# Attention stage: two groups of four heads per step, score matmuls alternating between row halves

### What does this kernel compute?

```python
q, k, v = split_heads(h @ Wq), split_heads(h @ Wk), split_heads(h @ Wv)   # h = layernorm(x), 16 batches of 128 x 512, 32 heads of 16
q, k = rope(q), rope(k)
w = softmax(q @ k.T * inv_sqrt_d + attention_mask)
a_k, a_v = split_heads(adapter @ Wk), split_heads(adapter @ Wv)           # adapter: 128 rows per batch here
a = tanh(gate) * softmax(q @ a_k.T * inv_sqrt_d)
x = x + (w @ v + a @ a_v) @ Wo
```

### What was edited?

A pass has eight steps of two groups instead of 16 of one. TensorE's score matmuls of a pair alternate between the two row halves and so between the two banks; it waits until both banks are free. Probabilities are transposed one pair behind the scores and values are read two pairs behind, two groups at a time. VectorE takes both groups of a pair in one block (add, add, maximum, maximum; for the adapter maximum, maximum, subtract, subtract). The general work, the copies and the normalisations are placed anew in the eight steps: turn-backs in steps 0 to 3, the projections in steps 1 to 5, with two (wo and av) in step 5, the stack transposes in steps 6, 7 and 7, the third of these after the transposes of the probabilities. The diff, cut ("..." stands for lines left out):

```diff
@@ -788,9 +788,11 @@
             block = part.enter_context(nc.Block())
             BS, BP, BO, BGEN = (0, 1), (2, 3), (4, 5), (6, 7)
 
-            def group(at, n, lag):
-
-                return (at(1), n - lag) if n >= lag else (at(2), n - lag + NG)
+            NU = NG // 2
+
+            def pair_of(at, u, lag):
+
+                return (at(1), u - lag) if u >= lag else (at(2), u - lag + NU)
 
             @block.sync
             def _(sp):
...
@@ -926,42 +934,47 @@
                         act.wait_ge(s_in[b0.p], b0.turn(32, 32))
                         wait(act, av_done, b0.at(1, -1))
                         nc.scalar.activation(ctxp[b0.p][0][:], ctxf[b0.p][:], ACT.Copy).then_inc(ctx_hi, 1)
-                    for n in range(NG):
-                        if n == 1 and b0:
+                    for u in range(NU):
+                        b, m = pair_of(at, u, 1)
+                        if b:
+                            exps(b, 2 * m)
+                            exps(b, 2 * m + 1)
+                        if u == 0 and b0:
                             act.wait_ge(xT_done, b0.at(1, 1))
                             wait(act, v_done, b0.at(1))
                             nc.scalar.activation(xTp[0][:].rearrange("p k t -> p (k t)"), bank[BGEN[1]][:], ACT.Copy)\
                                 .then_inc(xT_hi, 1)
-                        b, m = group(at, n, 1)
-                        if b:
-                            exps(b, m)
-                        if n % 4 == 1:
-                            b, m = group(at, n, 9)
+                        if u % 2 == 0:
+                            b, m = pair_of(at, u, 4)
                             if b:
-                                copy_oT(b, m // 4)
-                        if n == 3 and b0:
+                                copy_oT(b, m // 2)
+                        if u == 1 and b0:
                             copy_qk(b0, 0, q_done, q_out, q_rot)
+                        if u == 4 and b0:
+                            high(b0, 2, bank[BGEN[1]][:].rearrange("p (h d) -> p h d", d=HD), ak_done, ta_done, ak_hi)
...
+                        if u == 5 and b0:
                             high(b0, 0, rot[0][:], q_rot, tq_done, q_hi)
-                        if n == 9 and b0:
-                            high(b0, 2, bank[BGEN[1]][:].rearrange("p (h d) -> p h d", d=HD), ak_done, ta_done, ak_hi)
-                        if n == 10 and b0:
+                            copy_v(b0, 1, av_done, av_out)
+                        if u == 6 and b0:
                             high(b0, 1, rot[1][:], k_rot, tk_done, k_hi)
-                        if n == 11 and b0:
-                            copy_v(b0, 1, av_done, av_out)
-                        if 12 <= n < 15 and b0:
-                            copy_stack(b0, n - 12, (tq_done, tk_done, ta_done)[n - 12])
-                        b, m = group(at, n, 3)
+                            copy_stack(b0, 0, tq_done)
+                        if u == 7 and b0:
+                            copy_stack(b0, 1, tk_done)
+                        b, m = pair_of(at, u, 1)
                         if b:
-                            copy_pT(b, m)
+                            copy_pT(b, 2 * m)
+                            copy_pT(b, 2 * m + 1)
+                        if u == 7 and b0:
+                            copy_stack(b0, 2, ta_done)
                 run_steps(act, 2, step)
 
             @block.vector
...
@@ -969,27 +982,32 @@
                 dve.wait_ge(tanh_done, 1)
-                def self_max(b, n):
-                    i = n % 4
-                    dve.wait_ge(s_done, b.at(NG, n + 1))
-                    if n == 0:
+                def self_max(b, u):
+                    groups = (2 * u, 2 * u + 1)
+                    dve.wait_ge(s_done, b.at(NG, 2 * u + 2))
+                    if u == 0:
                         dve.wait_ge(s_in[b.p], b.turn(32, 32))
-                    wait(dve, t_done, b.at(NG, n - 3))
-                    nc.vector.tensor_tensor(sm4[i][:], bank[BS[n % 2]][:].rearrange("p (h k) -> p h k", h=4),
-                                            bc(amask[b.p][:].rearrange("p (a k) -> p a k", a=1), [P, 4, P]), ALU.add)\
-                        .then_inc(s_free, 1)
-                    dve.wait_ge(s_free, b.at(8, n + 1))
-                    nc.vector.tensor_reduce(mx4[i][:], sm4[i][:], AX, ALU.max).then_inc(s_max, 1)
-
-                def adapter_max(b, n):
-                    i = n % 4
-                    s = bank[BS[n % 2]][:].rearrange("p (h k) -> p h k", h=4)
-                    dve.wait_ge(s_done, b.at(NG, n + 1))
-                    wait(dve, t_done, b.at(NG, n - 3))
-                    nc.vector.tensor_reduce(mx4[i][:], s, AX, ALU.max).then_inc(s_max2, 1)
-                    dve.wait_ge(s_max2, b.at(8, n - 7))
-                    nc.vector.tensor_tensor(sm4[i][:], s, bc(mx4[i][:].rearrange("p (h a) -> p h a", a=1), [P, 4, P]),
-                                            ALU.subtract).then_inc(sub_dve, 1)
+                    for n in groups:
+                        wait(dve, t_done, b.at(NG, n - 3))
+                        nc.vector.tensor_tensor(sm4[n % 4][:], bank[BS[n % 2]][:].rearrange("p (h k) -> p h k", h=4),
+                                                bc(amask[b.p][:].rearrange("p (a k) -> p a k", a=1), [P, 4, P]), ALU.add)\
+                            .then_inc(s_free, 1)
+                    for n in groups:
+                        dve.wait_ge(s_free, b.at(8, n + 1))
+                        nc.vector.tensor_reduce(mx4[n % 4][:], sm4[n % 4][:], AX, ALU.max).then_inc(s_max, 1)
+
+                def adapter_max(b, u):
+                    groups = (2 * u, 2 * u + 1)
+                    dve.wait_ge(s_done, b.at(NG, 2 * u + 2))
+                    s = [bank[BS[e]][:].rearrange("p (h k) -> p h k", h=4) for e in range(2)]
+                    for n in groups:
+                        nc.vector.tensor_reduce(mx4[n % 4][:], s[n % 2], AX, ALU.max).then_inc(s_max2, 1)
+                    for n in groups:
+                        wait(dve, t_done, b.at(NG, n - 3))
+                        dve.wait_ge(s_max2, b.at(8, n - 7))
+                        nc.vector.tensor_tensor(sm4[n % 4][:], s[n % 2],
+                                                bc(mx4[n % 4][:].rearrange("p (h a) -> p h a", a=1), [P, 4, P]),
+                                                ALU.subtract).then_inc(sub_dve, 1)
 
...
@@ -1027,44 +1045,46 @@
                     following, b0, b1, b2 = at(0), at(1), at(2), at(3)
                     if b2:
                         ln.start(b2)
-                    for n in range(NG):
-                        if n == 1 and b0:
+                    for u in range(NU):
+                        if b1:
+                            (self_max if u < 4 else adapter_max)(b1, u)
+                        if u == 0 and b0:
                             dve.wait_ge(xT_hi, b0.at(1, 1))
                             wait(dve, v_done, b0.at(1))
...
-                        if n == 8 and b0:
-                            low(b0, 0, rot[0][:], q_hi, tq_done, q_lo)
-                        if n == 10 and b0:
-                            low(b0, 2, bank[BGEN[1]][:].rearrange("p (h d) -> p h d", d=HD), ak_hi, ta_done, ak_lo)
-                        if n == 9 and b2:
+                        if u < 4 and b2:
+                            norm(b2, u)
+                        if u == 4 and b2:
                             dve.wait_ge(otr_hi, b2.at(1, 1))
...
+                        if u == 4 and b0:
+                            low(b0, 2, bank[BGEN[1]][:].rearrange("p (h d) -> p h d", d=HD), ak_hi, ta_done, ak_lo)
+                        if u == 5 and b0:
+                            low(b0, 0, rot[0][:], q_hi, tq_done, q_lo)
...
-                        if n == 15 and b2:
-                            dve.wait_ge(p3_x, b2.at(1, 1))
-                            nc.vector.bn_stats(b2.of(stats), b2.of(x)).then_inc(p3_done, 1)
-                        if n == 13 and following:
+                        if u == 6 and b0:
+                            low(b0, 1, rot[1][:], k_hi, tk_done, k_lo)
+                        if u >= 6 and b0:
+                            copy_stack(b0, u - 6, (tq_done, tk_done)[u - 6])
+                        if u == 6 and following:
                             b = following
...
+                        if u == 7 and b2:
+                            dve.wait_ge(p3_x, b2.at(1, 1))
+                            nc.vector.bn_stats(b2.of(stats), b2.of(x)).then_inc(p3_done, 1)
+                        if u == 7 and b0:
+                            copy_stack(b0, 2, ta_done)
                 run_steps(dve, 3, step)
 
             @block.tensor
@@ -1081,22 +1101,24 @@
                         ins = nc.tensor.matmul(bank[g][:], lo[:, k, :], whi[:, k, :], start=False, stop=(k == KT - 1))
                     ins.then_inc(done, 1)
 
-                def scores(b, n):
```

(162 more changed lines are left out.)

### Where does the old version spend its time?

One profiled execution on the slowest core, in us unless ns is written; L12 is line 12 of the kernel. 1 busy time (PEld: TensorE's weight loads), 2 busy tenths in 40 slices (PEclk: granted clock), 3 DMA queues, 4 the chain that ended last, 5 costly groups with the idle time before them and its releaser, 6 DMA issues. The chain is left out here.

```text
span 1267.7 us, 25591 instructions
## 1 busy us (share of the span) xinstructions
PE 998.4 (79%) x8625; PEld 598.8 (47%) x8648; DVE 910.5 (72%) x1632; ACT 727.1 (57%) x1240; POOL 473.7 (37%) x475
## 2 busy tenths in 40 slices
PE   5660789999768999999999999999999993316450
PEld 3440344444334656555655565556555652315340
DVE  6997688888626888888888888888888884464220
ACT  3656666767426767676767676767676763103230
POOL 1108440000235534553455245524552333434653
PEclk8875899999989999999999999999999986557775
DMA  9930200000050000000000000000000001323765
GB/s 337 367 100 0 100 34 0 0 0 0 3 178 12 12 2 12 12 10 0 10 10 10 0 10 10 10 0 10 10 2 1 1 2 68 134 83 100 133 100 66
DMA packets 42454, 61.86 MB, mean 49 GB/s; under 512 B 3873, under 2 KB 22305, under 8 KB 41377
## 3 DMA queue, kind: packets, MB, share of 16 engines
q1 hardware_dynamic: 37024, 48.59, 11.1%
q0 software_dynamic: 5376, 12.59, 5.6%
HBM read 45.96 MB, written 15.20 MB: 48 GB/s over the span
## 5 line engine op out<-in xcount | busy, mean ns | idle before, releaser
L883 ACT ACTIVATE sm<-sm 128x512 f32<-128x512 f32 x256 | 160.8, 628 | 85.6 <-POOL sm L853 84.6
L888 ACT ACTIVATE pT<-bank 128x512 f32<-128x512 f32 x256 | 152.1, 594 | 62.0 <-PE bank L1118 58.5
L853 POOL TENSOR_TENSOR sm<-sm,mx 128x512 f32<-128x512 f32 x128 | 133.4, 1042 | 129.9 <-DVE mx L982 126.8
L1105 PE MATMUL bank<-ident_f,sm 128*128 128x128 f32 x1024 | 157.6, 277 | 0.3 <-ACT pT L888 0.3
L989 DVE TENSOR_REDUCE mx<-bank 128x4 f32<-128x512 f32 x128 | 88.1, 688 | 72.0 <-PE bank L1097 70.3
L1105 PEld LDWEIGHTS bank<-ident_f,sm 128*128 128x128 f32 x1024 | 119.3, 142 | 22.6 <-issue 1.2
L831 POOL TENSOR_TENSOR ctxp<-ctxf,ctxp 128x512 f16<-128x512 f32 x16 | 18.6, 1160 | 246.2 <-ACT ctxp L928 246.2
L1118 PE MATMUL bank<-pT,vaug 128*32 128x128 f32 x2048 | 109.3, 286 | 0.0
L978 DVE TENSOR_TENSOR sm<-bank,amask 128x512 f32<-128x512 f32 x128 | 87.3, 682 | 22.5 <-PE bank L1097 22.5
L1097 PE MATMUL bank<-stT,stT 64*128 64x128 f16 x1024 | 101.2, 219 | 2.4 <-DVE sm L978 1.5
L991 DVE TENSOR_TENSOR sm<-bank,mx 128x512 f32<-128x512 f32 x128 | 88.5, 691 | 4.4
(11 more groups left out here) (272 smaller groups left out, 2370.5 us busy)
## 6 DMA issues: line engine op xcount, KB each, us to landing
moe_raw<-w_dram SPq DMA_DIRECT2D x3, 1536.0 KB, 11.7
out_dram<-x SPq DMA_DIRECT2D x18, 256.0 KB, 2.3
x<-x_dram SPq DMA_DIRECT2D x16, 256.0 KB, 5.6
ctxT<-ctxT_dram SPq DMA_DIRECT2D x16, 256.0 KB, 5.5
ctxn<-ctx_dram SPq DMA_DIRECT2D x16, 256.0 KB, 5.0
raw<-ffn_gate_dram SPq DMA_DIRECT2D x4, 1024.0 KB, 9.7
raw<-ffn_up_dram SPq DMA_DIRECT2D x4, 1024.0 KB, 10.1
attn_w<-ffn_down_dram SPq DMA_DIRECT2D x4, 1024.0 KB, 7.6
```

Source lines behind the costliest of these rows:

```text
L853: nc.gpsimd.tensor_tensor(sm4[n % 4][:], sm4[n % 4][:], bc(mx4[n % 4][:].rearrange("p (h a) -> p h a", a=1), [P, 4, P]), ALU.subtract).the ...
L883: nc.scalar.activation(sm4[n % 4][:], sm4[n % 4][:], ACT.Exp).then_inc(exp_done, 1)
L888: nc.scalar.activation(pT[n % 2][:].rearrange("p h q -> p (h q)"), bank[BP[n % 2]][:], ACT.Copy)\
L1105: ins = nc.tensor.transpose(bank[BP[n % 2]][:, j * P:(j + 1) * P], sm4[n % 4][:, j, :], ident_f[:])
```

### What were the times without the change?

| what | value |
|---|---|
| median of 3 runs | 1270.78 us (1269.81 to 1271.53) |
| profiled execution | 1269.47 us, span 1267.7 us |
| whole span, busy | TensorE 79%, VectorE 72%, ScalarE 57%, GpSimd 37% |
| stretch 480 to 960 us, busy | TensorE 466.08 us (97%), VectorE 391.77 us (82%), ScalarE 332.76 us (69%), GpSimd 207.38 us (43%) |
| TensorE clock granted, 480 to 960 us | 1.00 |
| TensorE's waits, 480 to 960 us | turn-back L1126 for VectorE's o (L1004): 11.8 us in 11 waits; stack transposes L1137 for ScalarE's stT (L920): 1.8 us in 11 waits |

### What did the forecast say?

TensorE, busy 97% of the stretch, was taken to set the pace. New waits 6.0 less old waits 1.2 less saving 3.6 gave +1.2 us a batch, about +17 us in 15 periods: 1288 us, range 1255 to 1320.

### What happened to the run time?

The edit cost 3.0% of the run time.

The changed kernel takes 1308.53 us (1306.72 to 1310.13) against 1271.15 us before: 1.0298 times as long, 95% interval 1.0284 to 1.0312, which is +37.4 us. The profiled execution's span is 1306.4 us. The profile puts the loss into the self-attention loop.

What follows compares the result with a forecast made beforehand.

Steps and rivals of the forecast that it cites:

- TensorE's waits at the end of a batch: End of a batch: TensorE waits about 4.3 us for VectorE, and 0.4 us more for the last stack copy.
- sum of what comes: New TensorE waits at the end and start of a batch: 6.0 us, against about 1.2 us of waits before.
- the wait for the last stack copy: End of a batch: TensorE waits 0.4 us more for the last stack copy.
- The saving: TensorE's score matmuls and changes of work, pair by pair: 0.45 us a pair less, 3.6 us a batch.
- fewer changes of work: TensorE, each pair of groups: fewer changes between kinds of work save an estimated 0.15 us a pair.
- The waits behind VectorE's block: TensorE waits behind VectorE's four operations: about 4.3 us at a batch's end, 1.3 us at its start (second turn-back).
- The sum per batch: Self-attention loop, each batch: new waits 6.0 less old waits 1.2 less saving 3.6 us, net +1.2 us.
- The strongest way to the other side: Batch ends and starts: new waits overlap, half show, 3.6 us saved against 1.8 us, about 1244 us; faster had chance 0.28.

### Why was the prediction right in direction and too small?

The forecast was slower by 17 us, to 1288 us with 1320 us as the upper end; the kernel became slower by 37 us, 1308.5 us. The main cause is the one forecast, TensorE's waits at the end of a batch in the order by pairs. They account for about 2.1 of the 3.0%: with the loop only moved to another place in TensorE's code the kernel still took 1293.7 us, against 1268.3 us for the kernel before run beside it, and with one copy put earlier besides, on VectorE or on ScalarE, it took 1270.0 or 1266.7 us. What failed is the forecast's sum of what comes. It put nothing on the jump back of the loop, where instruction packets and longer stands cost the other 0.9%, about 11 us. It put nothing on the clock, which fell at most batch ends, about 3 us. And it put the wait for the last stack copy at 0.4 us, which measured 1.96 us.

- **The saving, forecast 0.45 us a pair and 3.6 us a batch: right in kind, somewhat small.** A pair's scores, transposes and value reads fell from 2.42 to 1.88 us, 8 x 0.54 = 4.3 us a batch; over whole batches at full clock TensorE's busy time fell from 40.96 to 36.78 us, 4.2 us. The scores fell from 0.64 to 0.33 us, and transposes and value reads together by 0.23 us, where the forecast had an estimate of 0.15 us for fewer changes of work, with no row behind it. The alternation had no part in it: with four scores in one half and then four in the other, the pair took 0.34 us and the kernel the same time. In the Trainium skill, TensorEngine Tiling (Array Packing), section Tiling Modes, row tiles work independently and a change of tiling mode drains the engine; the trace agrees in that eight scores over two row halves take hardly longer (0.33 us) than four in one (0.32 us); no run here shows the drain by itself.
- **The waits behind VectorE's block, forecast 4.3 us at the end of a batch and 1.3 us at its start: right in kind, the first 0.8 us too large.** Measured were 0.23 + 1.78 + 1.51 = 3.5 us and 1.11 us, the second in 2 of 11 batches only; in the others TensorE ran at half clock at that place and came later. With the second stack copy put ahead of the block of four operations on VectorE (and the loop moved), the 1.51 us vanished and 24 us came back, 1293.7 to 1270.0 us.
- **The wait for the last stack copy, forecast 0.4 us: mis-sized, 1.96 us.** The forecast gives no working for it; 0.4 us is about what is left of a copy of 1.0 us behind value reads of 0.6 us, if ScalarE starts it as soon as the stack is transposed. In ScalarE's program order it stands behind two copies of transposed probabilities, which wait for value reads that TensorE does only after the stack. With that one copy put first (and the loop moved), the wait fell to 0.39 us and the kernel from 1293.7 to 1266.7 us, 27 us.
- **The sum per batch, forecast +1.2 us: near, and partly by luck.** With the loop moved, batches at full clock took 43.55 us against 42.17 us before, +1.4 us: TensorE stood 6.8 us instead of 1.2 us and its work was 4.2 us shorter. The wait for the last copy was 1.6 us larger than forecast; waits behind VectorE 0.8 us smaller and a saving 0.6 us larger happened to make up for most of that.
- **The clock, left out.** With the new waits came stretches at half the clock at most batch ends (34 us from 480 to 960 us with the loop moved, none before). Batches that had one took 43.66 to 43.93 us instead of 43.55 us, so on the mean of 43.7 us the clock costs 0.2 us a batch, about 3 us in 15 periods. Either of the two copies put first brought this time down to 14 and 10 us, so 1 to 2 us of the 24 and 27 us are clock, as an estimate from 0.3 us for each batch with such a stretch. The 24 and 27 us are not to be added: the two together were not tried.
- **The place of the loop in TensorE's code, left out.** In the changed kernel instruction packets arrive in every pass (76 in all, 31 before), TensorE stands 4.3 us at the jump back instead of 2.0 us (five times from 480 to 960 us), and in the one followed here it then ran 5 us at half the clock. 215 instructions of satisfied waits ahead of the loop took the packets inside it and the longer stands away and gave back 0.9%, from 1.0298 to 1.0208. The kernel before, with its order untouched and 40 such instructions ahead of its loop, also got 76 packets and became 2.5% slower (1300.2 us). By a count of the built programs the changed kernel's loop (1,727 instructions) is 9 shorter than the old one, but starts 25 later and so ends 16 later in the code. That the old loop ended just short of a boundary between blocks of code is inferred from these positions, not seen directly.

In the Trainium skill, Runtime: NRT & Kernel Launch, section Instruction fetch mechanics, TensorE's instruction memory is given as 128 KiB, 2048 instructions, refilled in blocks of 16 KiB, and a taken branch whose target lies outside the current window of two pages waits for a DMA fetch. The packets here agree with the block (1.25 MB / 76 = 16.4 KB). The window of two pages does not agree: the loop before jumps back every 84 us, and from 560 to 960 us no instruction packet came. In the changed kernel 9 packets arrive from 640 to 730 us, one pass; as an estimate by that page a loop of 1,727 instructions lies in seven or eight blocks, depending on where it starts.

The strongest way to the other side had been that half of the new waits overlap, about 1244 us. They did not: in a batch at full clock TensorE stood 6.8 us, and all of the stands named show there one after the other.

### What carries over to other kernels?

Handing buffers over in pairs makes the work of the busiest engine cheaper and the blocks of the other engines longer; so follow, engine by engine and in program order, what stands ahead of the one copy that opens the next batch, and put that copy first. Here a single copy moved ahead was worth 24 to 27 us, about all that the new order had lost. When a loop with a large body changes, compare the instruction packets before and after: the same schedule was 2.5% slower for 40 instructions of satisfied waits in the code ahead of the loop, so a change in order and a change in the code's place have to be told apart by moving the loop alone.

### What did the runs show that had not been expected?

- Eight score matmuls over two row halves took 0.33 us alternating and 0.34 us one half after the other; four in one half took 0.32 us.
- A loop of 1,736 TensorE instructions ran without instruction packets from 560 to 960 us, and with 40 instructions of satisfied waits in the code ahead of it 38 packets arrived in that stretch, with stands of 3.3 us on average (16.5 us in 5) at the jump back.
- After a stand of 4.2 us with TensorE idle the granted clock was 0.50 for 5.1 us; after the stand of 1.96 us at another batch end it was 1.00 from 781.2 to 786.2 us, and after the same stand at a third it was 0.50 from 691 to 694 us. With the loop moved, where no stand is over 2 us, TensorE still ran 34 of 480 us at half clock.
